# Attention in FP32 over four overlapped groups, expert weights split later, and blocks gathered through a slot table

**Profile.** One profiled execution on the slowest core, in us unless ns is written; L12 is line 12 of the kernel. 1 busy time (PEld: TensorE's weight loads), 2 busy tenths in 40 slices (PEclk: granted clock), 3 DMA queues, 4 the chain that ended last, 5 costly groups with the idle time before them and its releaser, 6 DMA issues.

```text
span 382.6 us, 8404 instructions
## 1 busy us (share of the span) xinstructions
PE 319.6 (84%) x2770; PEld 251.4 (66%) x2771; DVE 212.2 (55%) x516; ACT 153.1 (40%) x361; POOL 77.3 (20%) x129
## 2 busy tenths in 40 slices
PE   4389677687777686999937999999999999999982
PEld 3378566576566466999924777777777777777750
DVE  0157788998999576776532444444444434444430
ACT  0113478887989423334412223233322323333220
POOL 5510010100110000057600113121121313122131
PEclk9879986986989688799967999999999999999995
DMA  7940066766674720038950121312222231322121
GB/s 258 390 166 2 1 195 200 208 215 183 191 231 130 231 73 4 0 96 271 287 109 27 27 43 27 55 27 41 41 41 41 29 53 27 42 41 41 15 21 22
DMA packets 27748, 39.25 MB, mean 103 GB/s; under 512 B 5969, under 2 KB 20177, under 8 KB 27601
## 3 DMA queue, kind: packets, MB, share of 16 engines
q1 hardware_dynamic: 19680, 25.42, 22.9%
q0 software_dynamic: 5456, 9.25, 11.9%
q10 hardware_dynamic: 2592, 4.33, 3.2%
HBM read 28.57 MB, written 10.42 MB: 102 GB/s over the span
## 4 chain that ended last, share of the span: by engine, by line
PE 56%; DVE 15%; DMA 9%; POOL 5%; issue 5%; ACT 5%; ACTq 1%; SPq 1%; POOLq 0%; DVEq 0%
PE bank L853 14%; PE bank L855 14%; PE bank L854 14%; PE bank L1072 5%; POOL slots_x L356 5%; DMA stage<-in_L_ffn_w 4%; DVE experts L221 3%; DMA hres<-in_pos 3%; PE bank L865 2%; DVE stats L547 2%; PE bank L1039 1%; ACT experts L217 1%; PE bank L939 1%; DVE hres L543 1%; DMA fw<-slots_x 1%
## 5 line engine op out<-in xcount | busy, mean ns | idle before, releaser
L853 PE MATMUL bank<-experts,fw 128*128 x350 | 104.7, 299 | 3.6 <-DVE fw L821 1.9
L855 PE MATMUL bank<-experts,fw 128*128 x350 | 104.5, 299 | 0.0
L854 PE MATMUL bank<-experts,fw 128*128 x350 | 104.5, 299 | 0.0
L366 POOL DMA_INDIRECT out<-fw,meta x25 | 38.8, 1553 | 149.1 <-DVE fw L812 149.1
L804 DVE SCALAR_TENSOR_TENSOR fw<-bank,fw 128x352 f32<-128x352 f32 x50 | 26.2, 524 | 50.7 <-ACT fw L516 50.7
L853 PEld LDWEIGHTS bank<-experts,fw 128*128 128x128 f16 x350 | 34.4, 98 | 20.9 <-issue 10.3
L516 ACT ACTIVATE fw<-bank 128x352 f32<-128x352 f32 x50 | 23.1, 463 | 61.5 <-PE bank L855 61.5
L855 PEld LDWEIGHTS bank<-experts,fw 128*128 128x128 f16 x350 | 34.5, 99 | 12.4
L854 PEld LDWEIGHTS bank<-experts,fw 128*128 128x128 f16 x350 | 34.5, 98 | 11.2
L521 ACT ACTIVATE fw<-bank 128x512 f16<-128x512 f32 x25 | 14.9, 597 | 57.8 <-PE bank L1072 57.8
L865 PE MATMUL bank<-experts 128*128 128x256 f32 x108 | 28.6, 423 | 5.6 <-DMA experts<-in_w_proj 5.6
(11 more groups left out here) (161 smaller groups left out, 531.1 us busy)
## 6 DMA issues: line engine op xcount, KB each, us to landing
stage<-in_L_ffn_w SPq DMA_DIRECT2D x24, 352.0 KB, 4.0
experts<-in_patches SPq DMA_DIRECT2D x9, 384.0 KB, 10.7
fw<-slots_x SPq DMA_DIRECT2D x25, 128.0 KB, 2.0
slots_x<-xh POOLq DMA_DIRECT2D x8, 397.5 KB, 5.0
stage<-in_L_ffn_w SPq DMA_DIRECT2D x8, 384.0 KB, 3.3
xh<-in_L_ffn_w SPq DMA_DIRECT2D x6, 352.0 KB
xh<-in_L_ffn_w SPq DMA_DIRECT2D x6, 256.0 KB
hres<-in_pos ACTq DMA_DIRECT2D x3, 384.0 KB, 12.1
```

The costliest lines, as they stand in the source:

```text
L366: pool.indirect_dma_start(acc, bass.IndirectOffsetOnAxis(meta[:, b, E:E + 1].bitcast(I32), 0), ysb[:, b % 2, :], None, compute_op=ALU.add) ...
L853: t.matmul(psum, stat(0), lo, start=first, stop=False)
L854: t.matmul(psum, stat(0), hi, start=False, stop=False)
L855: return t.matmul(psum, stat(1), hi, start=False, stop=last)
```

**Timings so far.**

- time of the profiled execution: 384.38 us
- its span: 382.6 us
- mean granted TensorE clock: 0.911
- TensorE, VectorE, ScalarE, GpSimd busy: 319.6, 212.2, 153.1, 77.3 us
- attention in the chain, first scores to the first residual after it: 50.2 to 135.3 us
- GpSimd scatters in the chain: 165.6 to 188.5 us
- first expert matmul of block 0 in the chain: 202.2 us
- last expert block's result scaled: 375.2 us

**Computes.**

```python
h = patches @ W_proj.T + b_proj + pos_emb                # 32 images x 36 tokens = 1152 tokens, D = 256
# attention on layernorm(h), 16 heads of 16, within one image, causal
s = (q @ k.T) * 16 ** -0.5
attn = where(causal, 1 + s + 0.5 * s * s, 0)
h = h + (attn @ v / (attn.sum(-1) + 1e-6)) @ Wo.T
# mixture of 8 experts, two for each token, plus a shared expert, on x = layernorm(h)
scores = softmax(x @ gate_w.T); topk_w, topk_i = top_k(scores, 2)
y = sum_e comb[:, e] * ((silu(x @ w1[e]) * (x @ w3[e])) @ w2[e])    # hidden 704
h = h + y + (silu(x @ sw1) * (x @ sw3)) @ sw2                       # hidden 384
```

**Change tried.** Attention: queries, keys and the attention output stay FP32 (8 score products of 216 columns for each group in place of 24 float16 ones; two products for each tile of the output projection in place of six). The stages of a group are spread over four turns of the loop: in turn g come the scores of g, the projection of g+1, the values of g-1, the return by query of g-2 and the turning back of g-3. The last turns run between the first output projections. The eviction of v moves from ScalarE to VectorE. The epsilon of the denominator comes in as a 109th row of the product.

Weights: three chunks are split at the end of the patch stage, none in attention, 24 beside the shared tiles, 21 in the first seven blocks (three in each). They are loaded from the end of the second layernorm on.

Routing: a table of token and weight for each slot is made by one product over 18 one-hot matrices; the normalised tokens are written to DRAM once in order, and each block is gathered from there by an indirect DMA on GpSimd, four blocks ahead.

```diff
-LATE_CHUNKS = ((), (0,), (1, 2), (3, 4), (5, 6), (7, 8), (9, 10), (11,), ())
+CHUNKS = E * 6
+IN_FRONT = 3
+IN_ATTENTION = 3
+IN_SHARED = (0, 0, 3, 4, 4, 4, 3, 3, 3)
+IN_BLOCK = 3
+AHEAD = 4
...
         @block.sync
...
-            for c in range(6):
-                load_expert_chunk(sp, 0, c)
...
+            for i in range(IN_ATTENTION):
+                load_chunk(sp, i)
...
+            for i in range(IN_ATTENTION, CHUNKS):
+                if i == IN_ATTENTION:
+                    sp.wait_ge(s("x2_out"), 16 * TILES)
+                    sp.wait_ge(s("x2_f"), TILES)
+                load_chunk(sp, i)
...
         @block.gpsimd
...
             for T in range(TILES):
-                for k in range(2):
-                    pool.indirect_dma_start(slots_x, bass.IndirectOffsetOnAxis(slot[:, k, T:T + 1], 0),
-                                            xh2[:, T, :], None).then_inc(s("scat"), 16)
+                pool.wait_ge(s("xh2_s"), T + 1)
+                pool.dma_start(x2d[tokens(T), :], xh2[:, T, :]).then_inc(s("x2_out"), 16)
+
+            def gather(b):
+                pool.indirect_dma_start(xblk[:, b % AHEAD, :], None, x2d,
+                                        bass.IndirectOffsetOnAxis(row_of[:, b:b + 1], 0)).then_inc(
+                                            s(f"x_in{b % AHEAD}"), 16)
...
         @block.scalar
...
+            for g in range(GROUPS):
+                squares(g, g % 2)
+                if g < GROUPS - 1:
+                    qk_ev(g + 1, (g + 1) % 2)
+                if g >= 1:
                     o_evict(g - 1)
...
-                for c in LATE_CHUNKS[T]:
-                    expert_hi(act, 6 + c // 6, c % 6)
+                for i in chunks_in("shared", T):
+                    chunk_hi(act, i)
...
+            for b in range(E - 1):
+                silu(b)
+                bx_hi(b + 1)
+                for i in chunks_in("block", b)[:-1]:
+                    chunk_hi(act, i)
+                h_hi(b)
+                chunk_hi(act, chunks_in("block", b)[-1])
...
         @block.vector
...
+            for g in range(GROUPS):
+                if g >= 1:
+                    v_ev(g, g % 2)
...
+                masked(g, g % 2, 0)
+                if g >= 3:
+                    oT_ev(g - 3, GT)
+                for r in range(1, 4):
+                    masked(g, g % 2, r)
+                if g >= 2:
+                    o_norm(g - 2, g % 2)
...
+            def tabulate():
+                J = 2 * TILES
+                dve.wait_ge(s("ramp_s"), 1)
+                step(v.scalar_tensor_tensor(gate_b, slotf.unsqueeze(2).to_broadcast([P, J, BLOCKS + 1]), 1 / P,
+                                            bidx[:, :].unsqueeze(1).to_broadcast([P, J, BLOCKS + 1]), ALU.mult, ALU.is_ge))
+                step(v.tensor_reduce(blks, gate_b[:, :, 1:], AX.X, ALU.add))
+                step(v.scalar_tensor_tensor(place, blks, -float(P), slotf, ALU.mult, ALU.add))
+                step(v.tensor_tensor(gate_b[:, :, 0:BLOCKS], gate_b[:, :, 0:BLOCKS], gate_b[:, :, 1:], ALU.subtract))
+                for k, w in enumerate((w_1, w_2)):
+                    half = slice(k * TILES, (k + 1) * TILES)
+                    v.tensor_tensor(rhs_b[:, half, :, 0], gate_b[:, half, 0:BLOCKS],
+                                    tok1.unsqueeze(2).to_broadcast([P, TILES, BLOCKS]), ALU.mult)
+                    v.tensor_tensor(rhs_b[:, half, :, 1], gate_b[:, half, 0:BLOCKS],
+                                    w.unsqueeze(2).to_broadcast([P, TILES, BLOCKS]), ALU.mult)
+                for j in range(J):
+                    v.tensor_scalar(hot_p[:, j, :], places, place[:, j:j + 1], None, ALU.is_equal).then_inc(s("hot_s"), 1)
...
             choose_experts()
             g_mul(0)
-            slot_weights()
             count_tokens()
+            place_tokens()
+            tabulate()
             shared_tile(0)
-            place_tokens()
+            blocks_experts()
             shared_tile(1)
-            blocks_experts()
+            rows_of_slots()
             for T in range(2, TILES):
                 shared_tile(T)
+                for i in chunks_in("shared", T):
+                    chunk_lo(dve, i)
             bx_lo(0)
...
-            for b in range(3):
+            for b in range(E - 1):
                 mul(b)
                 bx_lo(b + 1)
+                chunk_lo(dve, chunks_in("block", b)[0])
...
+                chunk_lo(dve, chunks_in("block", b)[1])
                 h_lo(b)
+                chunk_lo(dve, chunks_in("block", b)[2])
...
         @block.tensor
...
+            for g in range(GROUPS):
+                scores(g, g % 2)
...
+                if g >= 3:
+                    turn_o(g - 3, (g - 3) % 2)
+                if g < GROUPS - 1:
...
+                    project(g + 1, (g + 1) % 2)
+                if g >= 2:
+                    by_query(g - 2)
+                if g >= 1:
+                    values(g - 1, (g - 1) % 2)
...
             def up(b):
                 e = expert_of(b)
+                if b < E:
+                    pe.wait_ge(s("w_lo"), 6 * b + 6)
                 pe.wait_ge(s("bx_lo"), b + 1)
```

More of the change, by code:

```diff
@@ L101, in vit_moe @@
         assert o <= PDC * D + 4 * DC * D
[L102 to L110, removed]
+        xh1 = ob[:, 0:3 * D].rearrange("p (s d) -> p s d", s=3)
+        bias_b = ob[:, 3 * D:4 * D]
+        xblk = xh2[:, 0:AHEAD, :]
+        stage_third = xh2[:, TILES - 3:, :].rearrange("p t r -> p (t r)")[:, 0:STAGE]
+        assert 3 * D >= STAGE
         ident = sb("ident", [P, P])
@@ L146, in vit_moe @@
         csum = [over(8 + E), over(8 + E)]
-        lmax, esum, rsum, best1, best2, w_1, w_2, slot1f, slot2f = [over(TILES) for _ in range(9)]
+        lmax, esum, rsum, best1, best2, w_1, w_2 = [over(TILES) for _ in range(7)]
+        slotf, blks, place = [over(2 * TILES) for _ in range(3)]
+        empty = over(BLOCKS)
         blkf = over(BLOCKS)
[L149 to L152, removed]
         wts = sb("wts", [P, BLOCKS])
-        slot = sb("slot", [P, 2, TILES], I32)
+        row_of = sb("row_of", [P, BLOCKS], I32)
         blk = sb("blk", [P, BLOCKS], I32)
         bank = [ctx.enter_context(nc.psum_tensor(f"bank{i}", [P, 512], F32)) for i in range(8)]
-        OP = (0, 1, 5, 6)
+        OP = (0, 1, 2, 3)
         S = {}
@@ L178, in vit_moe, with expert_chunk @@
             s(f"px_in{T}")
+        for i in range(AHEAD):
+            s(f"x_in{i}")
         block = ctx.enter_context(nc.Block())
-        def expert_chunk(e, c):
+        def expert_chunk(i):
+            e, c = i // 6, i % 6
             if c < 4:
                 w, k = (w1, w3)[c // 2], c % 2
-                return c * HID, HID, [(P, 1, 0, HID, w[bass.ds(e, 1), k * P:(k + 1) * P, :].rearrange("e p n -> p e n"))]
-            rows = w2[bass.ds(e, 1)]
+                return c * HID, HID, [(P, 1, 0, HID, w[e:e + 1, k * P:(k + 1) * P, :].rearrange("e p n -> p e n"))]
@@ L197, in staged @@
[L197 to L221, removed]
+                (P, 2, 0, 2 * D, w2[e:e + 1, 3 * P:5 * P, :].rearrange("e (k p) n -> p (e k) n", p=P)),
@@ L223, in expert_at, with staged, arrived @@
+                (HLAST, 1, 2 * D, 3 * D, w2[e:e + 1, 5 * P:HID, :].rearrange("e p n -> p e n"))]
+        def staged(i):
+            return (stage[:, 0], stage[:, 1], stage_third)[i % 3]
+        def arrived(i):
+            e, c = i // 6, i % 6
+            return e * 32 + c // 3 * 16 + 16 if c % 3 < 2 else e * 48 + c // 3 * 32 + 16
         def expert_at(e, half, off, size):
             return experts[:, bass.ds(e * (2 * WEXP) + (half * WEXP + off), size)]
-        def expert_hi(act, e, c):
-            off, size, _ = expert_chunk(e, c)
-            split_hi(act, expert_at(e, 0, off, size), size, c, is_late(e), arrived(e, c))
@@ L230, in expert_lo, with load_chunk @@
[L230 to L233, removed]
+        def load_chunk(sp, i):
+            if i >= 3:
+                sp.wait_ge(s("w_lo"), i - 2)
+            for parts, k, lo, hi, src in expert_chunk(i)[2]:
+                sp.dma_start(staged(i)[0:parts, lo:hi].rearrange("p (k n) -> p k n", k=k),
+                             src).then_inc(s(f"stage_in{i % 3}"), 16)
@@ new lines, in chunk_hi, with chunk_lo @@
+        def chunk_hi(act, i):
+            off, size, _ = expert_chunk(i)
+            act.wait_ge(s(f"stage_in{i % 3}"), arrived(i))
+            nc.scalar.activation(expert_at(i // 6, 0, off, size), staged(i)[:, 0:size], ACT.Copy,
+                                 scale=WS).then_inc(s("w_hi"), 1)
+        def chunk_lo(dve, i):
+            off, size, _ = expert_chunk(i)
+            dve.wait_ge(s("w_hi"), i + 1)
+            nc.vector.scalar_tensor_tensor(expert_at(i // 6, 1, off, size), staged(i)[:, 0:size], WS,
+                                           expert_at(i // 6, 0, off, size), ALU.mult, ALU.subtract).then_inc(s("w_lo"), 1)
@@ L235, in tokens, with chunks_in @@
+        def chunks_in(part, n):
```

(209 more changed lines are left out.)

248 lines of the change are left out of this document (87 added, 161 removed).

**Forecast.** It took attention as nearly filling all three compute engines and the blocks as bound by TensorE. 383 - 28 (attention) + 2 (layernorm) + 9 (stretch to block 0) + 2 (blocks), less about 3 (patch stage), gave 365 us, between 354 and 375.

**Effect.** New time over old: 0.9595, so faster.

| | before | after |
|---|---|---|
| device time, median | 383.31 us (383.09 to 385.82, 4 runs) | 368.24 us (365.70 to 371.19, 4 runs) |
| ratio after to before | | 0.9595, 95% interval 0.9513 to 0.9677 |
| profiled execution, its span | 384.38, 382.6 us | 368.46, 366.7 us |
| mean granted TensorE clock | 0.911 | 0.942 |
| first scores of attention | 50.2 us | 43.7 us |

The kernel is 4% faster, but 42 us stood gained at the residual behind attention, and 16 are left at the end. Busy time in stretches, the columns as in the earlier trace rows: attention; routing and the table; three of the shared stage; one of the blocks.

The account below looks back on a forecast made before the run.

Parts of the forecast that it names:

- Attention drops to 5.3 us for a group, residual at 107 us: Attention without the splits: 5.3 us a group instead of 7.2 to 7.8, the first residual near 107 us, 28 us earlier.
- the 3 us that the prediction put down to the patch stage: Patch stage: overlap there was to take about 3 us off the total.
- The second layernorm gives back 2 us: Second layernorm, after attention: it was to cost about 2 us of the gain.
- 24 chunks at 1.8 to 2.1 us, about 40 us for the 21 that aren't there: Shared stage: three buffers make each chunk 1.8 to 2.1 us, about 40 us for the 21 not there in advance.
- About 13 us of routing ahead of them: Between logits and chunks: some 13 us of routing were to pass before the 21 chunks.
- 6 us forecast: Routing: the new slot table was to take about 6 us on VectorE.
- its stretch of 48 + 9 us: Stretch up to block 0: it was to grow by about 9 us, with block 0 starting near 185 us.
- The blocks, 2 us of delays: Expert blocks, bound by TensorE: three chunks bring VectorE to some 5.7 of 6.7 us; 2 us allowed for delays.
- The feared way to a slower kernel: First seven blocks: late chunks idle TensorE, its clock halves, adding 47 us, ending at 412 us; slower had chance 0.05.

**Why the total was right and some of its terms were not.**

The main cause of the measured 4% is in attention, and the main cause that it isn't more is in the shared stage. From the first scores to the first residual the kernel took 85.1 us before and 49.4 us after. With the splits of 36 chunks alone taken out of the kernel before (six experts' weights are zeros then, copied in by DMAs in place of the loads), it took 66.0 us, and the whole kernel 365.2 us in one run, where 382.0 us was measured beside it. So 19 us came from the splits, and the other 16.7 us with the FP32 scores and the overlap of four groups, which no run parts. Behind the logits 20.5 us were given back: the time from the reduced logits to the first expert matmul rose from 48.0 to 68.5 us, because the slot table holds up the chunks and three staging buffers then set their pace.

The steps one by one:

- *Attention drops to 5.3 us for a group, residual at 107 us.* The direction was right and the size wrong. A group took 4.40 us and the residual stood at 93.1 us, 42 instead of 28 us earlier (31 with the 3 us that the prediction put down to the patch stage; that stage gave 6.4, and why it gave more stays open). The mis-sized term is TensorE's: it was taken at the granted clock of 0.83 that the stretch had before, and 4.40 us is 0.83 of 5.3. That clock belonged to a stretch in which TensorE paused for the other two engines; with the pauses gone it worked 20.00 of 20 us and was granted 1.00. Taking out the splits alone was enough for the clock: from 60 to 80 us TensorE was granted 0.79 in the kernel before with them and 1.00 without them. But the groups took 5.5 us there, as their chain went through VectorE and ScalarE, and only with the rest of the change 4.40. The section "What's actually happening" of the Trainium skill's page "TensorE: Matmul & The Clock Gate" says that the clock's gate follows how busy the engine has lately been; the two stretches, 0.83 at 15.35 of 20 us and 1.00 at 20.00, agree. A stretch's busy share alone does not order the clocks, though: without the splits it was 1.00 at 16.77 of 20 us, and with them 0.79 at 16.21.
- *The second layernorm gives back 2 us.* Right: 1.9 us.
- *24 chunks at 1.8 to 2.1 us, about 40 us for the 21 that aren't there.* Right in mechanism and pace: 38.4 us, 1.8 us each, the round of one of three buffers (3.3 to 4.1 us for a load, 0.8 and 0.9 us for the halves). With six in place of three staging buffers after the change block 0 came 14 us earlier and the kernel took 354.3 us, ratio 0.9258 to the kernel before, where the change has 0.9595. The section "Anatomy of one DMA — SWDGE (gpsimd) path" of the page "DMA: Bandwidth & Descriptors" in the Trainium skill fits a DMA that GpSimd issues as about 2.0 us plus its bytes at 436 GB/s; carried over to these loads, which SyncE issues, that is an estimate of 2.8 us for 352 KB. The median here, with up to three in flight, was 3.3 us.
- *About 13 us of routing ahead of them.* This step failed. From the reduced logits to the first split it took 26 us (114.0 to 140.0), 21 of them behind the choice of experts (from 118.8 us). VectorE's time for the table was counted, 6 us forecast and 7 measured. Not counted was its product, 6.2 us that end 3 us behind VectorE's part (granted clock 0.74 from 128 to 132 us and 0.50 from 132 to 136), and that shared tiles stand behind it in the engines' orders, with the chunks behind the gate of tile 3: another 5.8 us. Without the table the stretch from logits to block 0 was 8.2 us shorter. So the stretch grew by 20.5 us where 9 were forecast. (The two terms of the prediction, 13 and 40 us, come to 53, its stretch of 48 + 9 us to 57; 4 us of it had no term.)
- *The blocks, 2 us of delays.* Right in kind: 3.2 us. VectorE's load fitted (5.72 us of the 7 from 214 to 221 us; 5.7 of 6.7 were forecast). The one gap, a pause of TensorE of 3.07 us, came when the last chunks of expert 7 arrived late (a load of 5.3 us in the chain at 225 us). The feared way to a slower kernel, the half clock in seven blocks, came in the start of block 0 alone: the clock was 0.50 from 182 to 188 us, behind TensorE's idle time in the shared stage, and the way from its first matmul to the turning of its hidden rows took 7.7 us against 6.2 before. From 188 to 300 us the clock was 1.00.

The sum stood at 365 us and 368.2 was measured because two errors of 11 us cancelled out: the gain up to the residual was undervalued (by 8 us in attention and 3 in the patch stage), and so was the cost of routing and shared stage. The direction rested on mechanisms that the runs bear out; the closeness of the total was luck.

**What to carry to other kernels.**

Work moved out of a stage where every engine is full pays there, but price it anew where it lands: with n staging buffers a stream costs (load + all its handlers) / n for each piece, and where that is above the stage's own pace, more buffers are worth more than another order (here 14 us against 4). When the engine that will bind gets rid of its pauses, reckon its durations at the full clock too, and not only at that of the profile before. And a small serial job (here a table of 10 us, from its first operation to the end of its product) costs most of its length, 8.2 us here, if a stream is tied behind it in the order of the engines.

**What the runs showed of the hardware.**

In the kernel before with the splits in attention left out, GpSimd filled six experts' weights with zeros in one run. That fill, 128 x 26112 FP32 elements, took 21.86 us, and a VectorE tensor_scalar of 128 x 256 that was issued a microsecond into it took 20.89 us, where the one of the tile before took 0.41 us. It held up the first scores (71.8 us, against 50.5 with a fill by DMAs), and the kernel took 385.8 us where it took 365.2 with the fill by DMAs (one run each). The section "Who interferes with whom" of the Trainium skill's page "SBUF — State Buffer" says that GpSimd and a VectorE instruction in a two-port mode exclude each other for a whole instruction; the trace agrees. Traffic of 374 GB/s of DMAs beside attention, in contrast, left its groups at 5.5 us, as long as with 84 GB/s.
